# Two fused weight products and their evacuations moved forward in the last tiles of an attention stage

**Trace summary.** The page is one execution under the profiler, slowest core; times in us unless marked ns, Lnnn a source line. Parts: engine busy times, 40 slices in busy tenths (PEclk is TensorE's granted clock), DMA queues, the critical chain, the costliest instruction groups (busy, mean ns, idle before and its releaser), DMA issues. The chain is left out here.

```text
span 1320.1 us, 44421 instructions
## 1 busy us (share of the span) xinstructions
PE 1270.8 (96%) x19156; PEld 1122.3 (85%) x19156; DVE 938.4 (71%) x2159; ACT 578.0 (44%) x1180; POOL 434.5 (33%) x419
## 2 busy tenths in 40 slices
PE   7899999999999999999999999996799999999995
PEld 5788888888888888888888888885799999999995
DVE  3566666666666666666666666684399999999997
ACT  3333323323233232332323323221588888888882
POOL 0121212111021110211102111010367777777785
PEclk9999999999999999999999999997799999999998
DMA  5001111110111101101011010111112222222211
GB/s 183 18 20 41 36 49 34 27 34 20 41 34 26 35 19 42 34 24 38 19 42 34 22 38 18 27 47 48 36 30 60 64 64 64 64 64 64 62 43 41
DMA packets 57513, 56.16 MB, mean 43 GB/s; under 512 B 9283, under 2 KB 51686, under 8 KB 57318
## 3 DMA queue, kind: packets, MB, share of 16 engines
q1 hardware_dynamic: 57046, 52.80, 13.8%
q10 hardware_dynamic: 272, 0.52, 0.1%
HBM read 36.51 MB, written 16.78 MB: 40 GB/s over the span
## 5 line engine op out<-in xcount | busy, mean ns | idle before, releaser
L645 POOL TENSOR_TENSOR prob<-prob,rowinv 128x512 f32<-128x512 f32 x64 | 67.4, 1054 | 476.9 <-DVE rowinv L528 476.9
L283 PE MATMUL proj_ps<-xT_hi,w_hi 128*128 128x512 f32 x512 | 208.4, 407 | 10.9 <-DVE w_lo L563 9.5
L535 DVE STREAM_TRANSPOSE probT<-prob 32x512 f32<-32x512 f32 x256 | 180.0, 703 | 40.3 <-POOL prob L645 37.7
L283 PE MATMUL proj_ps<-xT_hi,w_lo 128*128 128x512 f32 x512 | 201.1, 393 | 0.0
L283 PE MATMUL proj_ps<-xT_lo,w_hi 128*128 128x512 f32 x512 | 200.3, 391 | 0.0
L347 PE MATMUL o_ps<-wo_hi,vecT_hi 128*128 128x256 f32 x512 | 144.7, 283 | 5.9 <-DVE vecT_lo L584 5.9
L347 PE MATMUL o_ps<-wo_hi,vecT_lo 128*128 128x256 f32 x512 | 144.4, 282 | 0.0
L347 PE MATMUL o_ps<-wo_lo,vecT_hi 128*128 128x256 f32 x512 | 144.2, 282 | 0.0
L436 ACT ACTIVATE prob<-prob 128x512 f32<-128x512 f32 x64 | 40.4, 632 | 222.9 <-DVE prob L519 222.9
L514 DVE TENSOR_REDUCE rowmax<-score_ps 128x16 f32<-128x512 f32 x64 | 44.3, 692 | 110.5 <-PE score_ps L316 110.4
L283 PEld LDWEIGHTS proj_ps<-xT_hi,w_hi 128*128 128x128 f32 x512 | 96.6, 189 | 30.4 <-issue 11.7
(11 more groups left out here) (161 smaller groups left out, 3340.8 us busy)
## 6 DMA issues: line engine op xcount, KB each, us to landing
x_cols<-in_xT_dram SPq DMA_DIRECT2D x16, 512.0 KB, 4.1
x_res<-in_x_rows_dram SPq DMA_DIRECT2D x64, 128.0 KB, 2.1
y_rows<-y_nat SPq DMA_DIRECT2D x256, 32.0 KB, 1.6
c_nat<-y_rows SPq DMA_DIRECT2D x32, 256.0 KB, 2.7
out_dram<-y SPq DMA_DIRECT2D x64, 128.0 KB, 1.8
cqT<-in_ctxT_dram SPq DMA_DIRECT2D x32, 77.0 KB, 2.5
q_nat<-in_ctx_dram SPq DMA_DIRECT2D x32, 77.0 KB
qT<-in_L_attn_Wkv_dram SPq DMA_DIRECT2D x2, 512.0 KB, 8.3
```

The source lines that it names most:

```text
L283: ins = pe.matmul(dst[:], w[:, j, k, cols], t[:, k, :], start=(m == 0), stop=(m == 5))
L535: ins = dve.transpose(probT[b * L:(b + 1) * L, :, (b % 2) * L:(b % 2 + 1) * L], prob[b * L:(b + 1) * L, :, :])
L645: pool.tensor_tensor(prob[:], prob[:], rowinv[:].unsqueeze(2).broadcast_to([P, NH, L]), ALU.mult).then_inc(prob_done, 1)
```

**Starting point.**

| what | before |
|---|---|
| time, median of 3 (lowest to highest) | 1320.03 us (1319.99 to 1321.85) |
| the profiled execution's own time | 1322.01 us |
| its span in the profile | 1320.1 us |
| TensorE matmul busy | 1270.8 us, 96% |
| VectorE busy | 938.4 us, 71% |
| ScalarE busy | 578.0 us, 44% |
| GpSimd busy | 434.5 us, 33% |
| mean granted TensorE clock | 0.983 of full |
| first block ends, second begins | about 917 us into the span |

**Computes.**

```python
x = _layernorm(x + attention(x, Wq, Wkv, Wo))                  # stage 1
x = _layernorm(x + cross_attention(x, ctx_1024, ...))          # stage 2
x = _layernorm(x + tree(x, Wq, routers, leaf_values, Wout_w, Wout_b))
...
def tree(x, Wq, routers, leaf_keys, leaf_values, Wout_w, Wout_b):
    q = einsum('btd,ed->bte', x, Wq)
    gate = sigmoid(q @ routers.T)
    leaf_prob = leaf_probs(gate)            # product of branch probabilities, 8 levels
    ret = leaf_prob @ leaf_values
    return einsum('btd,ed->bte', ret, Wout_w) + Wout_b
```

**Patch.**

`fuse` is split. The gate product (`fuse_gate`) follows `context(62)` on TensorE. The first half of the leaf product with its bias rows (`fuse_leaves(0)`) stands between `project_out(62)` and `context(63)`, and the second half (`fuse_leaves(1)`) between `context(63)` and `project_out(63)`. ScalarE takes `gate_hi` before `context_hi(63)`, VectorE `gate_lo` before `context_lo(63)`. `leafw_lo` is taken before the last LayerNorm (`norm(63)`, `norm_out(63)`) in place of after it. The products themselves, their number and their tiles stay as they were; each part now waits for the evacuation of its own bank alone.

```diff
--- before.py
+++ after.py
@@ -348,27 +348,31 @@
                             m += 1
                     ins.then_inc(o_done, 1)
 
-                def fuse():
+                def emptied(n):
+                    pe.wait_ge(evac[n], evacs(max(m for m in PLACES if bank_of(m) == n)))
+
+                def fuse_gate():
                     pe.wait_ge(big_in, NBIG)
-                    pe.wait_ge(small_in, NSMALL)
-                    pe.wait_ge(leaf_sd_done, 2)
-                    for n in range(BANKS):
-                        last = max(m for m in PLACES if bank_of(m) == n)
-                        pe.wait_ge(evac[n], evacs(last))
+                    emptied(0)
                     for k in range(KT):
                         for e in range(KT):
                             ins = pe.matmul(proj_ps[0][:, k * D:(k + 1) * D], raw["fwq"][:, e, k * P:(k + 1) * P],
                                             raw["routers"][:, e, :], start=(e == 0), stop=(e == KT - 1))
                     ins.then_inc(fused, 1)
-                    for k in range(2):
-                        dst = proj_ps[1][:, k * D:(k + 1) * D]
-                        for e in range(KT):
-                            ins = pe.matmul(dst, leaf_sd[:, k, e, :], raw["wout"][:, e, :], start=(e == 0),
-                                            stop=(k == 1 and e == KT - 1))
-                        if k == 0:
-                            for half in range(2):
-                                pe.matmul(dst, cst["ones"][0:1, :], cst["bias_raw"][0:1, 1, :], start=False,
-                                          stop=(half == 1))
+
+                def fuse_leaves(k):
+                    if k == 0:
+                        pe.wait_ge(small_in, NSMALL)
+                        pe.wait_ge(leaf_sd_done, 2)
+                        emptied(1)
+                    dst = proj_ps[1][:, k * D:(k + 1) * D]
+                    for e in range(KT):
+                        ins = pe.matmul(dst, leaf_sd[:, k, e, :], raw["wout"][:, e, :], start=(e == 0),
+                                        stop=(k == 1 and e == KT - 1))
+                    if k == 0:
+                        for half in range(2):
+                            ins = pe.matmul(dst, cst["ones"][0:1, :], cst["bias_raw"][0:1, 1, :], start=False,
+                                            stop=(half == 1))
                     ins.then_inc(fused, 1)
 
                 for q in range(QK):
@@ -384,7 +388,11 @@
                         project_v(T + 1, 1)
                         scores(T + 1)
                         project_out(T - 1)
+                        if T == NT - 1:
+                            fuse_leaves(0)
                         context(T)
+                        if T == NT - 2:
+                            fuse_gate()
                         continue
                     q = QK + 2 + 4 * T
                     project_qk(q)
@@ -396,8 +404,8 @@
                     project_qk(q + 2)
                     scores(T + 1)
                     project_qk(q + 3)
+                fuse_leaves(1)
                 project_out(NT - 1)
-                fuse()
 
             def qk_home(q):
                 s, c = divmod(q, QK)
@@ -467,6 +475,10 @@
                         v_out(T + 1, 0)
                         v_out(T + 1, 1)
                         exp(T + 1)
+                        if T == NT - 1:
+                            act.wait_ge(fused, 1)
+                            act.activation(cst["gate_hi"][:].rearrange("p k e -> p (k e)"), proj_ps[0][:], ACT.Copy)\
+                                .then_inc(fused_hi, 1)
                         context_hi(T)
                         continue
                     q = QK + 2 + 4 * T
@@ -484,10 +496,7 @@
                     exp(T + 1)
                     qk_out(q + 2)
                     qk_out(q + 3)
-                act.wait_ge(fused, 1)
-                act.activation(cst["gate_hi"][:].rearrange("p k e -> p (k e)"), proj_ps[0][:], ACT.Copy)\
-                    .then_inc(fused_hi, 1)
-                act.wait_ge(fused, 2)
+                act.wait_ge(fused, 3)
                 act.activation(cst["leafw_hi"][:].rearrange("p k e -> p (k e)"), proj_ps[1][:], ACT.Copy,
                                scale=2.0 ** -DEPTH).then_inc(fused_hi, 1)
 
@@ -595,6 +604,10 @@
                         norm(T - 1)
                         inverse_sum(T + 1)
                         norm_out(T - 1)
+                        if T == NT - 1:
+                            dve.wait_ge(fused_hi, 1)
+                            dve.tensor_tensor(cst["gate_lo"][:].rearrange("p k e -> p (k e)"), proj_ps[0][:],
+                                              f(cst["gate_hi"][:]).rearrange("p k e -> p (k e)"), ALU.subtract)
                         context_lo(T)
                         continue
                     q = QK + 2 + 4 * T
@@ -610,14 +623,11 @@
                     qk_out(q + 2)
                     inverse_sum(T + 1)
                     qk_out(q + 3)
-                norm(NT - 1)
-                norm_out(NT - 1)
-                dve.wait_ge(fused_hi, 1)
-                dve.tensor_tensor(cst["gate_lo"][:].rearrange("p k e -> p (k e)"), proj_ps[0][:],
-                                  f(cst["gate_hi"][:]).rearrange("p k e -> p (k e)"), ALU.subtract)
                 dve.wait_ge(fused_hi, 2)
                 dve.scalar_tensor_tensor(cst["leafw_lo"][:].rearrange("p k e -> p (k e)"), proj_ps[1][:], 2.0 ** -DEPTH,
                                          f(cst["leafw_hi"][:]).rearrange("p k e -> p (k e)"), ALU.mult, ALU.subtract)
+                norm(NT - 1)
+                norm_out(NT - 1)
 
             @block.gpsimd
             def _(pool):
```

**Estimate beforehand.** A chain of single engines bounds the first block's end, open until the last leaf low part at 916.66 us; with full clock the last store comes near 914.1, a gain of 2.6 us, giving 1317.4 us, range 1315.8 to 1319.4.

**Effect.** Change in run time: -0.18%.

| what | before | after |
|---|---|---|
| median of 19 runs | 1320.14 us | 1318.57 us |
| lowest to highest | 1319.37 to 1323.42 us | 1317.58 to 1319.23 us |
| profiled execution, its own time | 1322.01 us | 1318.59 us |
| its span | 1320.1 us | 1316.8 us |

The ratio of after to before is 0.9982, with a 95% interval of 0.9975 to 0.9989: about 2.4 us less (1320.1 x 0.0018). The averages of the 19 runs differ by as much (1320.85 and 1318.49 us), the medians by 1.57 us, the two profiled executions by 3.42 us. These differ because the times of before are spread over 4.1 us, in a group near 1320 and a thinner one near 1322 us and above, and those of after over 1.7 us. The last two experiments show where the executions of before part.

What follows compares the result with a forecast made beforehand.

Steps and rivals of the forecast that it cites:

- That the clock comes back when the waits are filled: TensorE's waits of 3.35 and 2.52 us, filled: full clock expected, output products about 2.8 us in place of about 4.3.
- That moving the work out of the tail ends the block earlier: End of first block: the last store, near 914.1 us, ends it in place of the last leaf low part, 916.66.
- let the clock pay for the first leaf half: Chain before the last context product: leaf half costs 2.2 us, full clock brings 1.5 us; last output product wins 1.5.
- 0 to 1.5 us for that case: End of first block: the gain if the clock falls as before, 0 to 1.5 us.
- Each output product at the full clock: Output products of tiles 62 and 63: about 2.8 us each at full clock, in place of about 4.3.
- First leaf half with bias: Ahead of the last context product: eight instructions, about 2.2 us, meeting no wait and pushing the chain back.
- Context product of tile 63: Last context product, at 902.20 us before: 1.5 us earlier by the clock, 2.2 later by the leaf half, net 0.7 later.
- Last store issued: SyncE at the end of the first block: last store issued 0.8 us earlier, near 914.1 us.
- Start of the second block: Loads that waited for the barrier: 2.6 us earlier, from 916.66 to near 914.1 us.
- The second block kept it whole: Second block, starting with loads that waited for the barrier: keeps the whole gain of 2.6 us.
- "within 0.2%" was a little likelier than "faster by over 0.2%": Whole kernel: within 0.2% had chance 0.48, faster by over 0.2% 0.46, slower by over 0.2% 0.06.
- The rival in which the clock stays at half and the kernel becomes over 2 us slower: First leaf half over 4 us, output products slow, store ends after 919 us: 1322.8 us; slower by over 0.2% has 0.06.

Runs made afterwards that it cites:

- The last two experiments: The kernel before, unchanged, profiled in two more single executions: 1320.33 us and 1323.36 us.

**Why the prediction was right, and what it mis-sized.**

**The main cause.** The kernel became faster because TensorE no longer runs the last two output products of the attention stage at the half clock. Before, it stood idle for 3.35 and 2.52 us ahead of them and was then granted 0.50 for most of their length (the levels are 1.2 and 2.4 GHz): the first took 4.34 us and the second 4.30 us (the second from its first matmul to its last). With the fused products in these waits it was granted 1.00 and they took 2.83 and 2.81 us. The number that shows it is the time from the start of the context product of tile 62, ahead of all that changed, to the first load of the second block: with the real fused work left at the end as before, and only surplus products put in the two waits, it was 20.74 us; with the whole change 20.73 us; with the kernel before 23.58 us. The ratios of their times to before were 0.9980 (0.9971 to 0.9988) and 0.9982 (0.9975 to 0.9989).

**That the clock comes back when the waits are filled: right.** The opposite test agrees. With the gate product alone taken out of its wait, the output product behind it took 4.27 us again, the first load came 1.45 us later, and the ratio to before was 0.9995 (0.9985 to 1.0005). The Trainium skill, "TensorE: Matmul & The Clock Gate", Part 1, section "Wait — 56ns, not 53.3ns?", gives the distance between matmuls as the columns over 1.2 GHz when cold and over 2.4 GHz plus about 2.5 ns when warm; as an estimate from that page, 213 and 109 ns for 256 columns. The rows agree nearly: in these products matmuls started 0.21 us apart at a granted 0.50 and 0.11 to 0.12 us apart at 1.00.

**That moving the work out of the tail ends the block earlier: in the sum it brought nothing.** The prediction took as its gain the time from the new last store to the old last low part, 916.66 - 914.1 = 2.6 us, and let the clock pay for the first leaf half. That is the same sum seen from the other side, but it hides how it balances. At like clocks the two schedules are equal: 20.73 against 20.74 us with both output products at the full clock, and 22.18 against 22.18 us with the first at half and the second at full (the change without its gate filler, and an execution of the kernel before that happened to have that pattern). So with the clock at half in both products the change would, by inference, gain nothing; no trace has the change with a fallen clock. The prediction gave 0 to 1.5 us for that case, but its own terms give a small loss: a last store 2.2 us later, at 917.07 us, against the low part at 916.66. From the start of the last output product to the first load the change takes 7.77 us (906.08 to 913.85) where the surplus products' kernel takes 9.43 us (904.74 to 914.17), 1.66 us less; from the context product of tile 62 to the start of the last output product it takes 12.96 us in place of 11.31, 1.65 us more. The first leaf half stands in the chain for 2.01 us (900.51 to 902.52), and that spends what the tail gives.

**Sizes.** Each output product at the full clock: forecast 2.8 us, measured 2.83 and 2.81. First leaf half with bias: forecast 2.2, measured 2.01. Context product of tile 63: forecast 0.7 us later, measured 0.55 (9.40 us behind that of tile 62 in place of 8.85). Last store issued: forecast near 914.1, measured 913.44. Start of the second block: forecast 2.6 us earlier, measured 3.08 in the traces, of which 0.23 were there ahead of the change. The second block kept it whole, as forecast (404.7 us from its first load to the end, 405.1 before).

**The step that was off: from the gain in the trace to the time.** The prediction took 2.6 us from one profiled execution and subtracted them from the median, 1320.03, for 1317.4 us; the median came out at 1318.57. But the profiled execution was not a median one: it took 1322.01 us. The kernel before has executions with different shares of half clock at this very place. Counted up to the gate product behind it, the last output product took 2.93 us in one of 1320.33 us, 4.42 in that of 1322.01 us and 5.29 in two of 1323.36 and 1323.9 us. Against 5.89 us for both products at the full clock (2.96 and 2.93 in the kernel with surplus products), the profiled execution lost 2.87 us (8.76 - 5.89) and the one of 1320.33 us, near the median, 1.41 (7.30 - 5.89). About half of the cost was absent there, which fits a gain of 1.57 us between the medians and 3.42 us between the profiled executions. The gain over all runs lies between: the averages of 19 differ by 2.36 us, near the forecast 2.6, and it was above all the starting point that was too low. The median of the kernel before is itself a loose number, since its times lie in two groups: three sets of runs gave 1320.14 (19), 1320.06 (10) and 1321.18 us (35). The range, 1315.8 to 1319.4, held; the likeliest value was 1.2 us low. The forecast that "within 0.2%" was a little likelier than "faster by over 0.2%" was in place: the ratio is 0.18% below 1 and its interval reaches to both sides of 0.2%. The rival in which the clock stays at half and the kernel becomes over 2 us slower did not come about in the traced execution, and no run of after lies above 1319.23 us.

**Why the executions differ.** Four executions of one program had waits of 3.34 to 3.42 us and of 2.52 to 2.64 us at the same places; the first stretch at the half clock began near the end of the first wait or up to 1.3 us behind it, at about 897.5, 898.2, 898.6 or 899.1 us (worked out from the granted clock in windows of one microsecond), and the second wait was followed by a second such stretch in three of the four. The Trainium skill, "TensorE: Matmul & The Clock Gate", Part 1, section "What's actually happening", says that the monitor which grants the clock runs freely and does not start with the kernel, so that the point of change varies from run to run. The traces agree in that the place varies by over a microsecond under like activity; that the monitor is the reason was not tried.

**What stays open.** Each kernel's clock was seen in one traced execution (before in four), so that the two schedules cost the same at like clocks rests on two pairs of single traces. The median of the kernel with the first leaf half moved further forward, 1319.26 us, does not fit its traced 1317.42 us, and its second group of times was not traced. What VectorE's order (`gate_lo` ahead of the context's low part) costs by itself was not tried.

**What to carry to other kernels.**

Where TensorE waits a few microseconds ahead of a long product at the end of a stage, look at the granted clock behind the wait first: here filling two waits with surplus products, whose results were thrown away, gave the whole gain. Moving the useful ones there gave no more, because the 1.66 us that it took off the end met 1.65 us that it put into the chain. Count a product that meets no wait as a cost in the chain, even if it shortens the tail. And before an effect read from one trace is taken off a median, compare that execution's own time with the median: here they were 1.9 us apart, more than the 1.57 us by which the change moved the median. Where the times of a kernel lie in two groups, take the average over many runs beside the median.

**What the runs showed of the hardware.**

Waits of 2.52 to 2.64 us ahead of the last output product were followed by the half clock in three executions of before (0.66, 0.54 and 0.50 granted from 905 to 910 us) and by the full clock in one (1.00); waits of 1.34 to 1.54 us, with the fused or the surplus products ahead of them, were followed by 1.00 in every trace, and so was one of 2.18 us behind the second leaf half. Waits of 3.34 to 3.42 us ahead of the output product before it came with the half clock in all five traces that have them: it began at 897.5 us, 0.4 us before the product, at the earliest, and 1.3 us into the product at the latest. The time under the half clock can add up in one execution and not in the next: the unchanged kernel ranged over 4.1 us, and with the change over 1.7 us.
